# Attention row maxima in groups of two heads instead of four, by way of the value products' PSUM banks

## The chip, the cores and the metric

One core of one Trainium2 chip runs the whole program. The metric is device time in microseconds; of a program on one core that is the time of this core. The five engines are TensorE (PE: matmuls, and PEld its weight loads), VectorE (DVE), ScalarE (ACT), GpSimd (POOL) and SyncE (SP, which here only issues DMAs). Each has its own in-order queue; they meet through semaphores.

## What is computed

A language-model tower of one layer on 8 sequences of 256 tokens, width 256, float32: a quantised embedding table is looked up, attention with 16 heads of 16 and a position bias is added, and then a mixture of experts (64 experts, 6 per token) with a shared part. Only the attention matters here:

```python
q = (x @ Wq.T + bq).reshape(b, s, h, d).transpose(0, 2, 1, 3)
k = (x @ Wk.T + bk).reshape(b, s, h, d).transpose(0, 2, 1, 3)
v = (x @ Wv.T + bv).reshape(b, s, h, d).transpose(0, 2, 1, 3)
scores = jnp.einsum('bhqd,bhkd->bhqk', q, k) / jnp.sqrt(jnp.float32(d))
scores = scores + slopes[None, :, None, None] * dist[None, None]
attn = jax.nn.softmax(scores, axis=-1)
ctx = jnp.einsum('bhqk,bhkd->bhqd', attn, v)
```

## The kernel before

The program has three parts in time. First the table is scanned for its largest values (to about 157 us). Then attention and the gating of the experts run as a software pipeline over the 8 sequences ("batches"), to about 500 us. Last come the experts' matmuls and the sum of their outputs.

**The pipeline.** It is a loop over steps s = -1 to 10, and each step has 16 turns i = 0 to 15. Every engine has its own hand-written `step(s)`, which lists in order what this engine does in each turn, for several batches at once: s is the batch whose scores are made, q = s + 1 the one that is projected to Q, K and V, a = s + 2 the one whose embeddings are quantised and normalised (VectorE, turns 3 to 7), d = s - 1 the one whose context is divided and projected out, x = s - 2 the one that is normalised again and goes to the gate, r = s - 3 the one whose expert slots are chosen and whose rows POOL scatters to memory (12 indirect DMAs a batch).

**Softmax in two passes.** The maximum of each row of scores is wanted before the exponential, and the exponential is wanted with keys on the partitions. So in turn i TensorE makes the scores of head i (L1477) into one of two banks, pS, and VectorE reduces them to negated row maxima, `nmax` (L1116). The scores of turn i wait until the maxima of head i - 2 are there, since the bank is used again. Eight turns later (LAG) TensorE makes the same scores transposed (L1488) into pT; the maximum enters there as one more row (ROWS_B) of the Q matrix, against a row of ones in K, so that it is subtracted by the matmul itself. ScalarE then takes the exponential (L857), and every four heads TensorE multiplies with the values (L1505) into one half of `pC`: half 0 for heads 0 to 7, written in turns 12 and 0, half 1 for heads 8 to 15, written in turns 4 and 8. ScalarE copies half 0 out in turn 1 and half 1 in turn 9 (`context`, L794).

**How the maxima get into that row.** Four heads (MG = 4) make a group g = 0 to 3. `maxima_T` (L1462) transposes the group's 8 columns of `nmax` on TensorE in turns 4, 9, 13 and 0 of the next step (MSLOT), into a free part of the banks pX and pY, which the projections, the context transposes and the output projection use too. One turn later ScalarE copies the 8 x 128 result to `mrows` (L787, two places), and SyncE sends it by DMA to the row of Q (L513). Heads 4g to 4g + 3 are then transposed-scored from turn 4g + 8 on; the first of them waits for the DMA (`max_in`).

**SyncE's queue** also moves the three bfloat16 parts of the next batch's Q and K into their matrices, nine DMAs in turn 8 (after the last transposed scores of the batch before, turn 7) and four in turn 10 (`move_part`, L503; the second set waits for POOL's third part), in order with the row transfers, which come first in their turn. In steps 0, 1, 2 and 7 there is a large padding store as well. **ScalarE's turn 7** holds the two activations that normalise x2 (`rows_out_of`, L807), then the exponential of that turn.

Of the kernel before, what the change touches and what calls it, by code (L numbers as in the profile page):

```python
# [13 lines left out]
P = 128  # L14
# [3 lines left out]
QT = S // P  # L18
# [38 lines left out]
AHEAD = 2  # L57
MG = 4
LAG = 8
PVW = 4  # L60
# [3 lines left out]
NX = 3  # L64
MSLOT = (4, 9, 13, 0)
START, LIMIT, FRESH, WSLOT, EROW = 6, 7, 8, 9, 10
# [7 lines left out]
def tower(nc, ids, table, ts, wqk, wv, wo, bqk, bv, bo, slopes, gate, gbias, experts, sgu, sdown, out):  # L74
    with ExitStack() as ctx:
# [110 lines left out]

        mrows = [sb(f"mrows{i}", [MG * QT, P], BF16) for i in range(2)]
        PT = [sb(f"PT{i}", [P, QT, S]) for i in range(2)]
# [84 lines left out]
        pX, pY = pF  # L273
        p_mT = (pX[:, S:2 * S], pY[:, S:2 * S], pY, pX)
        p_qk = (pX, pY, pX, pY)
# [140 lines left out]
        def on(b):  # L416
            return 0 <= b < B

        def c_head(s, i):

            b, h = (s, i - LAG) if i >= LAG else (s - 1, i + H - LAG)
            return (b, h) if on(b) else None

        def m_group(s, i, later=0):

            if i - later not in MSLOT:
                return None
            g = MSLOT.index(i - later)
            b = s if i > MSLOT[3] + 1 else s - 1
            return (b, g) if on(b) else None  # L430
# [17 lines left out]

        NM = H // MG
        PADDING = (1, 2, 3, 8)  # L450
# [3 lines left out]
        def _(sp):  # L454
# [52 lines left out]
            def step(s):  # L507
                q = s + 1
                for i in range(H):
                    if mg := m_group(s, i, 1):  # L510
                        b, g = mg
                        sp.wait_ge(mrows_ok, b * NM + g + 1)
                        sp.dma_start(Qs[b % 2][ROWS_B:ROWS_C, g * MG:(g + 1) * MG, :].rearrange("p h (t q) -> p (h t) q", q=P),  # L513
                                     mrows[g % 2][:, :]).then_inc(max_in[g], 16)
                    if on(q) and i == 8:
                        if q >= 2:
                            sp.wait_ge(sT_ok, (q - 1) * H)
                        sp.wait_ge(qk32_ok, q * 4 + 2)
# [205 lines left out]
        def _(act):  # L724
# [56 lines left out]
            def maxima(b, g):  # L781
                act.wait_ge(mT_ok, b * NM + g + 1)
                if g >= 2:
                    act.wait_ge(max_in[g - 2], (b + 1) * 16)
                elif b > 0:
                    act.wait_ge(max_in[g + 2], b * 16)
                act.activation(mrows[g % 2][:, :], p_mT[g][0:MG * QT, 0:P], ACT.Copy).then_inc(mrows_ok, 1)  # L787

# [662 lines left out]
        def _(pe):  # L1451
# [8 lines left out]
            def maxima_T(b, g):  # L1460
                pe.wait_ge(max_ok, (b * NM + g + 1) * MG)
                pe.transpose(p_mT[g][0:MG * QT, 0:P], nmax[:, g * MG:(g + 1) * MG, :].rearrange("p h t -> p (h t)"),  # L1462
                             ident[:, :]).then_inc(mT_ok, 1)

            def step(s):
                q, d, x, r = s + 1, s - 1, s - 2, s - 3
                for i in range(H):
# [26 lines left out]
                    if back:  # L1494
                        b, h0 = back
                        pe.wait_ge(exp_ok, b * H + h0 + PVW)
                        if h0 == 0:
                            pe.wait_ge(v_done, 2 * (b + 1))
                        if h0 % (H // 2) == 0 and b > 0:
                            pe.wait_ge(ctx_ok, 2 * b - (1 if h0 == 0 else 0))  # L1500
                        for kt in range(QT):
                            for h in range(h0, h0 + PVW):
                                rows = slice(h % 4 * VW, (h % 4 + 1) * VW)
                                cols = slice(h // 4 % 2 * S, (h // 4 % 2 + 1) * S)
                                ins = pe.matmul(pC[rows, h // 8, cols], V[b % 2][:, kt, h, :], PT[h % NPT][:, kt, :],  # L1505
                                                start=(kt == 0), stop=(kt == QT - 1))
                        ins.then_inc(pv_ok, 1)
                    if i == 0 and on(s - 1):
                        if s >= 2:
                            pe.wait_ge(res_ok, 2 * (s - 2) + 1)  # L1510
                        else:
                            pe.wait_ge(qk32_ok, 7)
                            pe.wait_ge(mrows_ok, 1)
                        maxima_T(s - 1, 3)
                    if i == 1 and on(q):
                        pe.wait_ge(xn_ok, q + 1)
                        if s >= 2:
                            pe.wait_ge(res_ok, 2 * (s - 1))
                        elif s == 1:
                            pe.wait_ge(mrows_ok, 3)  # L1520
                        elif s == 0:
                            pe.wait_ge(v_done, 2)
                        else:
                            pe.wait_ge(consts_ok, 1)
                        transpose2(lambda t: xn[:, t, :], pY, P).then_inc(xnT_ok, 1)
                    if i in (2, 3, 4, 5) and on(q):
                        mm = i - 2
                        if mm == 0:
                            pe.wait_ge(xT_ok, q + 1)
                            if s >= 1:  # L1530
                                pe.wait_ge(mrows_ok, s * NM)
                            elif s == 0:
                                pe.wait_ge(qk32_ok, 3)
                            else:
                                pe.wait_ge(bias_ok, 1)
# [5 lines left out]
                        ins.then_inc(qk_ok, 1)  # L1541
                    if i == 4 and on(s):
                        if not on(q):
                            pe.wait_ge(mrows_ok, s * NM)
                        maxima_T(s, 0)
                    if i in (6, 10) and on(d):
                        pe.wait_ge(ctx_ok, 2 * d + (1 if i == 6 else 2))
                        if i == 6:
                            pe.wait_ge(mrows_ok, min(s * NM + 1, B * NM))
                            if on(q):  # L1550
                                pe.wait_ge(qk32_ok, q * 4 + 3)
                        elif on(x):
                            pe.wait_ge(x2T_ok, 2 * (x + 1))
# [27 lines left out]
                    if i in (9, 11) and on(q):  # L1581
                        t = (9, 11).index(i)
                        if t == 1:
                            pe.wait_ge(v_done, q * 2 + 1)
                            if on(s):
                                pe.wait_ge(mrows_ok, s * NM + 2)
                        elif on(r):
# [6 lines left out]
                        ins.then_inc(v_ok, 1)  # L1594
                    if i == 9 and on(s):
                        if not on(q):
                            pe.wait_ge(prefix_used, r + 1)
                        maxima_T(s, 1)
                    if i == 11 and on(x):
                        pe.wait_ge(x2T_ok, 2 * (x + 1))  # L1600
                        if not on(q):
                            if on(s):
                                pe.wait_ge(mrows_ok, s * NM + 2)
                            else:
                                pe.wait_ge(prefix_used, r + 1)
                        for t in range(QT):
# [4 lines left out]
                    if i == 12 and on(d):  # L1611
                        pe.wait_ge(cn_ok, 2 * d + 2)
                        transpose2(lambda t: cn[:, t, :], pX, P).then_inc(cnT_ok, 1)
                    if i == 13 and on(s):
                        if on(q):
                            pe.wait_ge(v_done, 2 * (q + 1))
                        if on(x):
                            pe.wait_ge(esig_ok, x + 1)
                        maxima_T(s, 2)
                    if i in (14, 15) and on(d):  # L1620
                        t = i - 14
                        pe.wait_ge(cT_ok, d + 1)
                        if t == 1:
                            if on(s):
                                pe.wait_ge(mrows_ok, s * NM + 3)
                            else:
# [162 lines left out]
```

## Time and profile before

| | us |
|---|---|
| median of 3 runs | 844.3 (841.36 to 846.64) |
| the profiled execution | 842.34 |
| its span, first to last instruction | 840.5 |
| TensorE, VectorE, ScalarE, POOL busy | 571.7, 619.7, 423.4, 348.4 |
| mean granted clock of TensorE | 0.917 |

The span is what the profile covers; the execution has 1.8 us more around it. Busy times are sums over parts with different limits, so what bounds the pipeline has to be read from its own stretch, about 180 to 446 us.

### The profile page before, as it was taken

Reading aid. Unit: us, or ns where it says so; the run is one execution under the profiler, and the core shown is the slowest. Engines: PE = TensorE matmul, PEld = TensorE weight load, DVE = VectorE, ACT = ScalarE, POOL = GpSimd, SP = SyncE. Lnnn points to the kernel's source line nnn. Section 1 sums busy time; section 2 is a strip of 40 time slices with the busy share of each in tenths; the row PEclk is TensorE's granted clock in tenths of the full one; section 3 lists DMA queues with packets and bytes.
Section 4 is the critical chain, followed back from the end, with each engine's and each line's share of the span. In section 5 each row is a group of like instructions: output and inputs, shape, how many; then the busy total and the mean of one; then the engine's idle time right before and its main releaser. Section 6 shows DMA issues by size and latency. Waiting matters only on the chain.

```text
span 840.5 us, 16030 instructions
## 1 busy us (share of the span) xinstructions
PE 571.7 (68%) x3937; PEld 450.6 (54%) x3937; DVE 619.7 (74%) x1687; ACT 423.4 (50%) x735; POOL 348.4 (41%) x392
## 2 busy tenths in 40 slices
PE   2040000347789779787886169999999999999982
PEld 1030000234556455555453168888888888888872
DVE  6789999526787999967784665676666667676588
ACT  3577775225566565636452104656555555555310
POOL 7860000122221273653544762555555555555400
PEclk9999999968999898959795569999999999999996
DMA  8999995196953527456611225565766565555396
GB/s 319 410 418 426 425 427 219 27 167 89 171 134 50 69 89 113 88 114 73 192 62 54 101 101 160 167 187 172 219 187 183 169 203 153 162 149 162 102 420 247
DMA packets 71885, 154.96 MB, mean 184 GB/s; under 512 B 10590, under 2 KB 53909, under 8 KB 67974
## 3 DMA queue, kind: packets, MB, share of 16 engines
q1 hardware_dynamic: 55846, 114.67, 47.4%
q0 software_dynamic: 13056, 36.55, 12.0%
q10 hardware_dynamic: 2942, 3.25, 1.1%
q8 instruction: 18, 0.29, 0.2%
q14 instruction: 23, 0.19, 0.1%
HBM read 153.63 MB, written 45.56 MB: 237 GB/s over the span
## 4 chain that ended last, share of the span: by engine, by line
PE 44%; DVE 25%; DMA 13%; issue 7%; ACT 6%; POOL 3%; SPq 1%; ACTq 0%; DVEq 0%; POOLq 0%
PE pT L1673 18%; DMA ring<-in_table 8%; PE pF L1681 7%; DVE ring L954 7%; PE pS L1663 4%; PE pC L1505 3%; DMA ring<-mrows 3%; DVE nmax L1116 3%; POOL xs L665 3%; ACT ring L885 2%; PE pF L1539 2%; PE pF L1456 2%; DVE ring L1442 2%; PE pS L1477 2%; PE pT L1488 1%
## 5 line engine op out<-in xcount | busy, mean ns | idle before, releaser
L714 POOL DMA_INDIRECT ys<-ring x160 | 153.2, 958 | 135.5 <-DVE ring L1399 69.5
L1673 PE MATMUL pT<-ring 128*128 128x128 f32 x1280 | 173.9, 279 | 15.5 <-ACT ring L885 10.4
L1673 PEld LDWEIGHTS pT<-ring 128*128 128x128 f32 x1280 | 155.3, 191 | 27.5 <-ACT ring L885 17.7
L885 ACT ACTIVATE ring<-ring 128x768 f32 x160 | 133.8, 837 | 18.9 <-PE pF L1681 17.1
L1116 DVE TENSOR_REDUCE nmax<-pS 128x2 f32<-128x512 f32 x128 | 87.6, 690 | 63.2 <-PE pS L1477 61.1
L665 POOL DMA_INDIRECT xs<-x,slot_u x96 | 93.2, 971 | 82.2 <-DVE slot_u L1281 53.7
L736 ACT ACTIVATE ring<-ring 128x3072 f32<-128x3072 f32 (+3 forms) x36 | 89.6, 2501 | 40.3 <-DMA ring<-in_table 40.2
L954 DVE TENSOR_TENSOR ring<-ring 128x3072 f32<-128x3072 f32 (+3 forms) x32 | 98.7, 3085 | 10.6 <-ACT ring L736 9.7
L1406 DVE TENSOR_TENSOR ring<-ring,pT 128x128 f32<-128x128 f32 x160 | 45.7, 286 | 75.8 <-ACT ring L870 74.9
L1681 PE MATMUL pF<-ring 128*128 128x256 f32 x320 | 95.7, 381 | 0.3 <-DVE ring L1406 0.3
L870 ACT ACTIVATE ring<-pT 128x128 f32<-128x128 f32 x160 | 44.1, 276 | 98.4 <-PE pT L1673 97.9
L1477 PE MATMUL pS<-ring 102*128 102x256 bf16 x256 | 54.7, 299 | 38.5 <-DVE nmax L1116 27.7
L1456 PE MATMUL pF<-ident,ring 128*128 128x128 f32 x64 | 12.6, 329 | 99.6 <-ACT ring L755 99.1
L1399 DVE TENSOR_SCALAR ring<-pF,ring 128x256 f32<-128x256 f32 x160 | 76.8, 480 | 0.4 <-PE pF L1681 0.4
L857 ACT ACTIVATE ring<-pT 128x512 f32<-128x512 f32 x96 | 56.1, 589 | 34.2 <-PE pT L1488 34.1
L1372 DVE COPY ring<-pS 128x256 f32<-128x256 f32 x160 | 67.0, 419 | 2.1 <-PE pS L1663 0.8
L1456 PEld LDWEIGHTS pF<-ident,ring 128*128 128x128 f32 x64 | 8.9, 171 | 104.3 <-ACT ring L755 99.2
L1488 PE MATMUL pT<-ring 103*128 103x256 bf16 x256 | 54.6, 300 | 12.2 <-DMA ring<-mrows 11.0
L1663 PE MATMUL pS<-ident,ring 128*128 128x128 f32 x320 | 61.0, 273 | 0.8 <-issue 0.6
L1477 PEld LDWEIGHTS pS<-ring 102*128 102x128 bf16 x256 | 24.6, 107 | 56.1 <-DVE nmax L1116 35.8
L1663 PEld LDWEIGHTS pS<-ident,ring 128*128 128x128 f32 x320 | 44.9, 141 | 17.2 <-issue 1.6
L1681 PEld LDWEIGHTS pF<-ring 128*128 128x128 f32 x320 | 48.6, 192 | 0.7 <-DVE ring L1406 0.7
(256 smaller groups left out, 1014.6 us busy)
## 6 DMA issues: line engine op xcount, KB each, us to landing
ring<-in_experts SPq DMA_DIRECT2D x160, 384.0 KB
ring<-in_table SPq DMA_DIRECT2D x30, 1536.0 KB, 15.6
ring<-xs SPq DMA_DIRECT2D x160, 137.0 KB
ring<-parts SPq DMA_DIRECT2D x96, 128.0 KB, 4.9
ring<-ys SPq DMA_DIRECT2D x8, 1536.0 KB, 17.1
xs<-padrow SPq DMA_DIRECT2D x4, 2192.0 KB, 9.5
ys<-ring POOLq DMA_INDIRECT x160
ring<-in_table SPq DMA_DIRECT2D x3, 768.0 KB, 12.2
```

The source lines that it names most:

```text
L665: pool.indirect_dma_start(xs[:, :], bass.IndirectOffsetOnAxis(slot_u[r % NX][:, t, k:k + 1], 0), x2[r % NX][:, t, :], None).then_inc(scat_ ...
L714: pool.indirect_dma_start(ys, bass.IndirectOffsetOnAxis(row_u[:, j:j + 1], 0), y_t[j], None)\
L736: act.activation(rows_in, rows_in, ACT.Abs).then_inc(abs_ok, 1)
L885: act.activation(stage[j % NSTAGE], w_ring[:, bass.ds(slot, WROW)], ACT.Copy).then_inc(staged_ok, 1)
L954: dve.tensor_tensor(flat_rows(wide[:, 0:rows, :]), flat_rows(wide[:, 0:rows, :]), rows_of_chunk(n, rows), ALU.max)\
L1116: dve.tensor_reduce(nmax[:, i, :], pS[i % 2][:, :].rearrange("p (t k) -> p t k", t=QT), AX_X, ALU.max, negate=True).then_inc(max_ok, 1)
L1372: dve.tensor_copy(xT_t[j % 2], pS[j % 2][:, 0:KC * P]).then_inc(tx_ok, 1)
L1399: dve.tensor_scalar(y_t[j], pF[j % 2][:, 0:D], picked[j // PICK][:, j % PICK, 0:1], None, ALU.mult)\
L1477: ins = pe.matmul(pS[i % 2][:, t * S:(t + 1) * S], Qs[s % 2][0:ROWS_B, i, t * P:(t + 1) * P], Ks[s % 2][0:ROWS_B, i, :], start=True, stop= ...
L1663: ins = pe.transpose(pS[j % 2][:, c * P:(c + 1) * P], x_t[j][:, c * P:(c + 1) * P], ident[:, :])
L1673: ins = pe.matmul(pT[j % 2][:, w * P:(w + 1) * P], stage[j % NSTAGE][:, c * 2 * P + w * P:c * 2 * P + (w + 1) * P], xT_t[j % 2][:, c * P:( ...
L1681: pe.matmul(pF[j % 2][:, 0:D], h_t[j % 2], stage[j % NSTAGE][:, 2 * D:3 * D], start=True, stop=True)\
```

## The change

Groups have two heads (MG = 2), so there are eight of them, g = 0 to 7. Group g is transposed in turn 2g + 2 (the last one in turn 0 of the next step), at the end of the turn, and copied and sent one turn later. The transposes go into `pC`: half 0 for groups 0 to 4, half 1 for 5 to 7, while that half is between its copy-out and its next value products. `mrows` has four places. On TensorE the transposes wait for the maxima of the group, for the copy of the group before, and for the half's context copy; the value products wait for the row copies of their half. The waits that kept the old transposes apart from the other users of pX and pY go, and waits on those other users take their place.

```diff
-MG = 4
+MG = 2
-MSLOT = (4, 9, 13, 0)
+MBUF = 4
...
-        mrows = [sb(f"mrows{i}", [MG * QT, P], BF16) for i in range(2)]
+        mrows = [sb(f"mrows{i}", [MG * QT, P], BF16) for i in range(MBUF)]
...
-        p_mT = (pX[:, S:2 * S], pY[:, S:2 * S], pY, pX)
+        p_mT = [pC[:, 0 if (g + 1) * MG < H - PVW else 1, :] for g in range(H // MG)]
...
         def m_group(s, i, later=0):
-            if i - later not in MSLOT:
+            slot = i - later
+            if slot % MG or slot < 0:
                 return None
-            g = MSLOT.index(i - later)
-            b = s if i > MSLOT[3] + 1 else s - 1
+            b, g = (s, slot // MG - 1) if slot else (s - 1, NM - 1)
             return (b, g) if on(b) else None
...
-                                     mrows[g % 2][:, :]).then_inc(max_in[g], 16)
+                                     mrows[g % MBUF][:, :]).then_inc(max_in[g], 16)
...
             def maxima(b, g):
                 act.wait_ge(mT_ok, b * NM + g + 1)
-                if g >= 2:
-                    act.wait_ge(max_in[g - 2], (b + 1) * 16)
+                if g >= MBUF:
+                    act.wait_ge(max_in[g - MBUF], (b + 1) * 16)
                 elif b > 0:
-                    act.wait_ge(max_in[g + 2], b * 16)
-                act.activation(mrows[g % 2][:, :], p_mT[g][0:MG * QT, 0:P], ACT.Copy).then_inc(mrows_ok, 1)
+                    act.wait_ge(max_in[g - MBUF + NM], b * 16)
+                act.activation(mrows[g % MBUF][:, :], p_mT[g][0:MG * QT, 0:P], ACT.Copy).then_inc(mrows_ok, 1)
...
             def maxima_T(b, g):
-                pe.wait_ge(max_ok, (b * NM + g + 1) * MG)
+                pe.wait_ge(max_ok, b * H + (g + 1) * MG)
+                due(pe, mrows_ok, b * NM + g)
+                if b > 0 and (g + 1) * MG < H - PVW:
+                    pe.wait_ge(ctx_ok, 2 * b - 1)
+                elif b > 0:
+                    pe.wait_ge(ctx_ok, 2 * b)
                 pe.transpose(p_mT[g][0:MG * QT, 0:P], nmax[:, g * MG:(g + 1) * MG, :].rearrange("p h t -> p (h t)"),
                              ident[:, :]).then_inc(mT_ok, 1)
...
-                        if h0 % (H // 2) == 0 and b > 0:
-                            pe.wait_ge(ctx_ok, 2 * b - (1 if h0 == 0 else 0))
+                        if h0 % (H // 2) == 0:
+                            if b > 0:
+                                pe.wait_ge(ctx_ok, 2 * b - (1 if h0 == 0 else 0))
+                            pe.wait_ge(mrows_ok, b * NM + ((H - PVW) // MG - 1 if h0 == 0 else NM))
...
-                    if i == 0 and on(s - 1):
...
-                        maxima_T(s - 1, 3)
...
-                    if i == 4 and on(s):
-                        if not on(q):
-                            pe.wait_ge(mrows_ok, s * NM)
-                        maxima_T(s, 0)
...
-                            if on(s):
-                                pe.wait_ge(mrows_ok, s * NM + 2)
...
-                    if i == 9 and on(s):
-                        if not on(q):
-                            pe.wait_ge(prefix_used, r + 1)
-                        maxima_T(s, 1)
...
-                    if i == 13 and on(s):
...
-                        maxima_T(s, 2)
...
+                    if mg := m_group(s, i):
+                        maxima_T(*mg)
```

## Rows read from the trace of the kernel before

**Rows 1.** The page's slices, 21 us each, in tenths: TensorE, VectorE, granted clock.

```profile
PE   2040000347789779787886169999999999999982
DVE  6789999526787999967784665676666667676588
PEclk9999999968999898959795569999999999999996
```

**Rows 2.** Waits of TensorE, 180 to 446 us: in total, times, longest.

```profile
PE pS L1477 <- DVE nmax L1116: 27.7, 21, 3.0
PE pT L1488 <- DMA ring<-mrows: 11.0, 8, 3.2
```

**Rows 3.** Stretches: length, busy PE, PEld, DVE, ACT, POOL; clock; DMA share, GB/s.

```profile
283.44:317.73 34.29, 28.04 (x206) 18.48 (x209) 31.86 (x108) 19.92 (x44) 18.54 (x20) 0.90 0.49 97
317.73:351.20 33.47, 27.96 (x205) 18.48 (x209) 31.10 (x108) 19.86 (x44) 19.11 (x20) 0.91 0.54 99
351.20:388.25 37.05, 33.23 (x203) 20.83 (x202) 27.02 (x101) 18.98 (x44) 17.96 (x20) 0.74 0.50 89
```

**Rows 4.** Timeline of TensorE: turn 12 of steps 1, 3, 5, 6; start, duration, [idle].

```profile
228.45 0.39 PE L1488 MATMUL pT<-ring 103*128 103x256 bf16 x2 [1.84 <-DMA ring<-mrows]
...
293.20 0.39 PE L1488 MATMUL pT<-ring 103*128 103x256 bf16 x2 [1.04 <-DMA ring<-mrows]
...
360.79 0.61 PE L1488 MATMUL pT<-ring 103*128 103x256 bf16 x2 [2.23 <-DMA ring<-mrows]
...
397.77 0.61 PE L1488 MATMUL pT<-ring 103*128 103x256 bf16 x2 [3.15 <-DMA ring<-mrows]
```

**Rows 5.** Timeline: row transfers issued by SyncE, and the last one's reader.

```profile
224.54 0.72 SPq L513 DMA_DIRECT2D ring<-mrows  x1
...
392.14 0.72 SPq L513 DMA_DIRECT2D ring<-mrows  x1
...
435.82 0.65 SPq L513 DMA_DIRECT2D ring<-mrows  x1
...
437.80 0.39 PE L1488 MATMUL pT<-ring 103*128 103x256 bf16 x2 [1.01 <-DMA ring<-mrows]
```

**Rows 6.** Timeline of POOL: the first scatter of step 7.

```profile
428.51 1.04 POOL L665 DMA_INDIRECT xs<-x,slot_u  x1 [14.31 <-DVE slot_u L1281]
```

**Rows 7.** Timeline of VectorE: maxima of head 13, steps 1, 3, 6.

```profile
230.69 1.29 DVE L1116 TENSOR_REDUCE nmax<-pS 128x2 f32<-128x512 f32 x2 [3.35 <-PE pS L1477]
...
295.50 0.69 DVE L1116 TENSOR_REDUCE nmax<-pS 128x2 f32<-128x512 f32 x1 [0.82 <-PE pS L1477]
...
401.64 0.69 DVE L1116 TENSOR_REDUCE nmax<-pS 128x2 f32<-128x512 f32 x1 [4.09 <-PE pS L1477]
```

**Rows 8.** Timeline: SyncE's moves in steps 0 and 6, step 1's first scores.

```profile
198.87 2.53 SPq L503 DMA_DIRECT2D ring<-parts  x4
...
205.17 0.39 PE L1477 MATMUL pS<-ring 102*128 102x256 bf16 x2 [1.43 <-DMA ring<-parts]
...
386.18 5.18 SPq L503 DMA_DIRECT2D ring<-parts  x8
```

**Rows 9.** Timeline: a transpose with what follows it, and ScalarE's copies.

```profile
308.96 0.27 PE L1462 MATMUL pF<-ident,nmax 128*8 128x128 f32 x1
309.07 0.38 PE L1477 MATMUL pS<-ring 102*128 102x256 bf16 x2
...
L787 ACT ACTIVATE mrows<-pF x32: 250/251/268, 187.8 to 435.5; 8x128 bf16<-8x128 f32 x32
```

**Rows 10.** Timeline of ScalarE and TensorE, turns 7 and 8 of step 4.

```profile
312.57 1.08 ACT L807 ACTIVATE x<-emb,rstd 128x256 f32<-128x256 f32 x2
...
315.18 0.39 PE L1477 MATMUL pS<-ring 102*128 102x256 bf16 x2 [2.98 <-DVE nmax L1116]
...
315.83 0.60 ACT L857 ACTIVATE ring<-pT 128x512 f32<-128x512 f32 x1 [2.18 <-PE pT L1488]
...
317.66 0.66 PE L1505 MATMUL pC<-ring,V 128*32 128x256 f32 x4
```

More of the change, by code:

```diff
@@ L422, in c_head @@
             return (b, h) if on(b) else None
+        NM = H // MG
         def m_group(s, i, later=0):
-            if i - later not in MSLOT:
-                return None
-            g = MSLOT.index(i - later)
-            b = s if i > MSLOT[3] + 1 else s - 1
+            slot = i - later
+            if slot % MG or slot < 0:
+                return None
+            b, g = (s, slot // MG - 1) if slot else (s - 1, NM - 1)
             return (b, g) if on(b) else None
@@ L447, in tile_values @@
                 skip_runtime_bounds_check_because="the tile table is clamped to these bounds where it is made")[1]
-        NM = H // MG
         PADDING = (1, 2, 3, 8)
@@ L1507, in step @@
                         ins.then_inc(pv_ok, 1)
-                    if i == 0 and on(s - 1):
[L1509 to L1513, printed above, removed]
-                        maxima_T(s - 1, 3)
                     if i == 1 and on(q):
@@ L1518, in step @@
                             pe.wait_ge(res_ok, 2 * (s - 1))
[L1519 to L1522, printed above, removed]
+                        elif s >= 0:
+                            pe.wait_ge(v_done, 2 * (s + 1))
                         else:
@@ L1529, in step @@
                             pe.wait_ge(xT_ok, q + 1)
-                            if s >= 1:
-                                pe.wait_ge(mrows_ok, s * NM)
-                            elif s == 0:
-                                pe.wait_ge(qk32_ok, 3)
+                            if s >= 2:
+                                pe.wait_ge(res_ok, 2 * (s - 2) + 1)
+                            elif s >= 0:
+                                pe.wait_ge(qk32_ok, 4 * s + 3)
                             else:
@@ L1541, in step @@
                         ins.then_inc(qk_ok, 1)
-                    if i == 4 and on(s):
-                        if not on(q):
-                            pe.wait_ge(mrows_ok, s * NM)
-                        maxima_T(s, 0)
                     if i in (6, 10) and on(d):
@@ L1548, in step @@
                         if i == 6:
-                            pe.wait_ge(mrows_ok, min(s * NM + 1, B * NM))
                             if on(q):
                                 pe.wait_ge(qk32_ok, q * 4 + 3)
+                            else:
+                                pe.wait_ge(res_ok, 2 * (s - 2) + 1)
                         elif on(x):
@@ L1601, in step @@
                         if not on(q):
[L1602 to L1605, printed above, removed]
+                            pe.wait_ge(prefix_used, r + 1)
                         for t in range(QT):
@@ L1613, in step @@
                         transpose2(lambda t: cn[:, t, :], pX, P).then_inc(cnT_ok, 1)
-                    if i == 13 and on(s):
[L1615 to L1618, printed above, removed]
-                        maxima_T(s, 2)
                     if i in (14, 15) and on(d):
@@ L1623, in step @@
                         if t == 1:
-                            if on(s):
-                                pe.wait_ge(mrows_ok, s * NM + 3)
-                            else:
+                            if on(q):
+                                pe.wait_ge(v_done, 2 * (q + 1))
+                            if on(x):
                                 pe.wait_ge(esig_ok, x + 1)
```

## The prediction, made before the changed kernel ran

> **What bounds the kernel now.** I read the slices of the page first, then the waits of TensorE, then the timeline around each long wait. The slices show that neither TensorE nor VectorE is full in the attention part, and that TensorE's granted clock moves between its two levels, 1.2 and 2.4 GHz, there [rows 1]. The waits say whom TensorE waited for between 180 and 446 us: VectorE's row maxima, 27.7 us in 21 waits, and the row of copied maxima on its way by DMA, 11.0 us in 8 waits [rows 2]. Three stretches, each from turn 8 of a step to turn 8 of the next (steps 3 to 6), show two regimes. In the two of 34.29 and 33.47 us VectorE is busy 31.86 and 31.10 us, so it is the bound but for 2.4 us each. The third takes 37.05 us with VectorE busy only 27.02 us: TensorE is busy 33.23 instead of 27.96 us for the same work, because its clock is 0.74 instead of 0.91 [rows 3].
>
> Five of the eight waits are at turn 12 of a step, where scores^T of head 4 need the second group of maxima. Four of them are listed: 1.84, 1.04, 2.23, 3.15 us in steps 1, 3, 5, 6 [rows 4]; step 4 repeats step 3 (1.05), and the other three, 0.47 + 0.17 + 1.01 us, are in the last batch. After the waits of 1.84 and 1.04 us TensorE goes on at full speed (0.39 us for a pair of matmuls). After 2.23 and 3.15 us the pair takes 0.61 us: the clock has fallen to the lower level, and in step 5 it stays there to the next step, which is the 37.05 us stretch.
>
> What the transfer costs depends on what SyncE issued before it. The last one, with nothing ahead, was issued at 435.82 and its reader started at 437.80: 1.98 us. Behind the moves of the next batch's Q and K parts it was 3.91 us (224.54 to 228.45) and 5.63 us (392.14 to 397.77) [rows 4, 5].
>
> From 428.51 us on POOL's scatters are back to back, and the end of attention follows them, not TensorE [rows 6]. What is gained before that moves the whole rest forward one for one; what is gained after it is hidden.
>
> **The change, part by part.**
>
> *The lead of the rows.* Before, group 1 (heads 4 to 7) was transposed at turn 9 and read at turn 12. After it, the group of heads 2g and 2g+1 is transposed at the end of turn 2g+2 and read at turn 2g+8, so nearly six turns instead of three. The rows of head 4 leave at turn 6 and are issued ahead of the Q and K moves of turn 8, not behind them. Even at 5.63 us they are there before turn 12. So the five waits at turn 12 go. What is late next:
>
> - Step 1: nothing. VectorE sat idle 3.35 us behind the wait [rows 7]; the full 1.84 us is gained: 1.8.
> - Steps 3 and 4: VectorE, which was idle only 0.82 us there in step 3 [rows 7]; step 4 repeats it with 0.84. Gain 0.8 each: 1.6.
> - Step 5: the wait (2.23 us) and the fall of the clock. From TensorE: 37.05 - 2.23 - (33.23 - 27.96) = 29.55 us. From VectorE: 27.02 busy + the 2.4 us that it keeps in the full steps = 29.4 us. Both say 29.5; I take a gain of 7.0 of the 7.5, since smaller waits will fill some of it.
> - Step 6: VectorE idles 4.09 us there [rows 7]. The new order puts heads 6 and 7 at turn 9 on SyncE, behind nine moves. They took from 386.18 on, nine at 5.18/8 us each [rows 8]. The issue of heads 4 and 5 now goes first, after ScalarE's copy in turn 7, which I place at 387.0; with 0.7 us for it the moves start at 387.7 and end near 393, counting a pause for their inputs. At 5.63 us the rows land at 398.5. Head 6 would be ready at turn 14: the wait of 3.15 us began at 394.62, and in step 1 turn 14's reductions began 2.2 us after turn 12's start [rows 4, 7], so about 397.2. A wait of 1.3 us stays. Gain 3.4 of up to 4.7.
> - Step 7: 0.4 for the first of its three waits.
>
> *SyncE's queue in step 0.* The second set of moves, at 198.87, started right after the row transfer that waited for the copy of turn 9, and step 1 then waited 1.43 us for the moves [rows 8]. Now the row transfer of turn 6 stands before the first nine moves: I place it at 191.4 to 192.1, nine moves end at 197.3, then 0.7 us for the next row transfer, and the second set starts at 198.0. Gain 0.8, at most 1.4, at least nothing.
>
> *Added on TensorE:* 32 transposes. At full clock the scores behind one start 0.11 us after it [rows 9]; at the lower clock I allow twice that. Each new wait on the maxima of head i-1 is one that the scores of turn i+1, next in TensorE's queue, made anyway; the waits for the context copies and for the previous row copy are on ScalarE instructions one to three turns old. In steps bound by VectorE the transposes hide behind its reductions, and if that cover goes they cost 0.9 us a step. In steps 0, 1, 5, 6, 7, where TensorE leads after turn 12, two extra ones fall in that stretch: 5 x 2 x 0.11 to 0.22 = 1.1 to 2.2 us.
>
> *Added on ScalarE:* 32 copies at 0.25 us [rows 9], 1 us a step of 34, where it is busy 19.9 [rows 3]. The new place that matters is turn 7. ScalarE's copy there waits for TensorE's transpose at the end of turn 6, which waits for the maxima of head 5, and behind it in the queue stand two x2 activations (1.08 us, at 312.57 in step 4) and the exponentials that end at 316.43. With the copy first they end at 315.18 + 0.1 + 0.3 + 0.3 + 1.1 + 0.6 = 317.6; their reader, the value products, started at 317.66 [rows 10]. So it just fits in steps 3 to 5. In step 6 it does not: +0.3 us. Added costs together I put at 2.3 us. The bounds are 1.1 (transposes alone) and 16.6 (32 x 0.52 us, a transpose and a copy each time in series); I take the low part because in every steady step either VectorE or an idle ScalarE covers them.
>
> *Added on the DMA side:* 32 issues of 0.65 to 0.72 us on SyncE [rows 5], 2.9 us a step on a queue that otherwise waits; with 2 heads each transfer holds half the data. That a row transfer took 1.98 us alone and 5.63 in company says that the wait ahead, not the size, sets it. The Trainium skill's page "DMA: Bandwidth & Descriptors", in its anatomy of one DMA, gives a fixed cost of about 2 us whatever the size, so splitting buys nothing per transfer; were the 32 added ones served one after another, the sum would be 64 us worse. The trace agrees with the size of the fixed cost (1.98 us), not with the series.
>
> *Four copy places, the other banks:* reuse is four groups back instead of two, eight turns either way. No price. The waits taken from the projections and the context transposes were for copies already made: no row shows TensorE waiting there. Nothing gained.
>
> **Sum.** 0.8 + 1.8 + 1.6 + 7.0 + 3.4 + 0.4 = 15.0, less 2.3, is 12.7 us. The profiled execution took 842.3 us (span 840.5), so 829.6 by its own time. The median of the three runs is 844.3, 2.0 above; 844.3 - 12.7 = 831.6 us is my forecast, with 826 to 836 of its own.
>
> **Rivals.**
>
> A. *Waits go, the clock falls all the same.* TensorE idles up to 2.98 us before turn 7 in the steps bound by VectorE, and runs the next turns at the lower clock [rows 10]; a step could carry that to its end without any DMA wait. Against: in steps 3 and 4 it did recover, with 1.04 us idle at turn 12. Then 5.0 us of step 5 and 1.1 of step 6 don't come: 844.3 - 6.6 = 837.7 us.
>
> B. *The late transfer only changes place.* Heads 6 and 7 go out behind nine moves, heads 8 and 9 behind the other four. If ScalarE's turn 7 is later than I place it, all moves slide, and turn 14 waits over 2 us in steps 5 and 6 with the same fall of the clock: 10.4 us lost, 844.3 - 2.3 = 842.0 us. For it: 5.63 us in step 6. Against: two more turns of slack. The same page of the Trainium skill, on queues, rings and completion order, says that a DMA engine takes its queue's descriptors in ring order, so a small row transfer stands behind the moves issued before it; the trace agrees, 5.63 against 1.98 us [rows 4, 5].
>
> C. *Slower: the head of ScalarE's queue at turn 7.* The margin worked out above is 0.1 us. If the value products of turn 8 wait some 1 us or more at the lower clock, after 2.98 us of idleness, the clock may not recover, and steps 1 to 4 look like step 5. Price 37.05 - 33.47 = 3.6 us in each of four, 14.4; step 5's 7.0 us is lost, leaving 5.7 gained: 844.3 + 14.4 - 5.7 = 853.0 us. Below about 1 us of extra wait it costs only itself. Against: ScalarE's share of a step is 58%, and the exponentials were early by over 1 us.
>
> **How the numbers follow.** Forecast 0.58, A 0.20, B 0.14, C 0.08. About 1% (8.4 us: below 835.9, above 852.7) is what a measurement of this kernel tells from no change. Faster by over 1%: most of the forecast's share and a little of A, 0.60. Within: the rest of A, B and a part of C, 0.33. Slower: 0.07. The range goes from 824 (added costs near nothing, all of the 1.3 us in step 6 and the 7.5 in step 5 gained, and a fall of the clock less in step 7) to 841.5, which holds A and the near half of B.
>
> **What would show it.** Right: no DMA wait at turn 12; the stretch of step 5 at some 30 us with clock near 0.9; steps 3 and 4 shorter by 0.8 with VectorE idle below 0.3 us at turn 13; 64 transposes, 64 copies, 64 row transfers; the first scatter of the last chain near 416 instead of 428.51. Wrong: a clock of 0.75 in any step; waits for row transfers at turn 14 or 0 over 2 us; value products of turn 8 waiting for exponentials.

## The result, and the profile after

The changed kernel takes 840.64 us (median of 20 runs, 836.50 to 843.63); the kernel before, run beside it, 846.43 us (20 runs, 840.43 to 863.35). The ratio is 0.994, with an interval of 0.992 to 0.996: faster by some 5 us, within 1% of before, where 12.7 us were forecast. All ratios leave out the runs that lie more than 1.5% above the fastest of their kernel (4 of these 20 of the kernel before); medians and ranges are of all runs. The two profiled executions are equal: 842.69 us (span 840.9, granted clock 0.916) against 842.34 (span 840.5, 0.917). What differs is the spread, 7 us against 23.

One correction to the text ahead: it says nine moves in turn 8. It is eight, as its own row shows ("x8", [rows 8]), and four later: twelve a batch.

The slices of the changed kernel, to be laid beside [rows 1]:

```profile
PE   2040000345898787798796169999999999999982
DVE  6789999525768999998675665666766666676588
PEclk9999999967799998989875569999999999999997
```

Slice 10 (189 to 210 us) has fallen from 8 to 7 in the clock and slice 11 from 9 to 7; slice 18 (357 to 378 us, in step 5) has risen from 5 to 8, and slice 21 (420 to 441 us) has fallen from 9 to 7. So something was lost early, something gained later. To place it I took from both timelines the start of the first Q and K projection of each step, and for the end the first scatter of step 7, which everything after follows:

| step | 0 | 1 | 2 | 3 | 4 | 5 | 6 and 7, to the scatter | sum |
|---|---|---|---|---|---|---|---|---|
| before | 25.88 | 29.91 | 30.44 | 34.61 | 34.22 | 40.70 | 50.03 | 245.8 |
| after | 32.33 | 29.91 | 29.96 | 33.81 | 33.68 | 33.85 | 52.25 | 245.8 |
| difference | +6.4 | 0 | -0.5 | -0.8 | -0.5 | -6.9 | +2.2 | 0 |

In these two executions 8.7 us are gained in steps 2 to 5, and as much is lost in two places, step 0 and the end. Neither loss was forecast.

The first one, by the timeline of the changed kernel:

```profile
193.42 0.38 PE L1468 MATMUL pC<-ident,nmax 128*4 128x128 f32 x1 [3.52 <-DVE nmax L1117]
...
193.84 0.27 ACT L788 ACTIVATE mrows<-pC 4x128 bf16<-4x128 f32 x1 [3.94 <-PE pC L1468]
194.13 0.59 SPq L514 DMA_DIRECT2D ring<-mrows  x1
194.77 5.21 SPq L504 DMA_DIRECT2D ring<-parts  x8
...
200.02 0.67 SPq L514 DMA_DIRECT2D ring<-mrows  x1
...
206.24 0.61 PE L1494 MATMUL pT<-ring 103*128 103x256 bf16 x2 [3.12 <-DMA ring<-mrows]
...
209.67 0.61 PE L1483 MATMUL pS<-ring 102*128 102x256 bf16 x2 [1.76 <-DMA ring<-parts]
...
398.37 0.39 PE L1494 MATMUL pT<-ring 103*128 103x256 bf16 x2 [1.60 <-DMA ring<-mrows]
...
400.88 0.63 PE L1483 MATMUL pS<-ring 102*128 102x256 bf16 x2
...
408.81 0.44 SPq L496 DMA_DIRECT2D xs<-padrow  x1
409.30 1.93 SPq L514 DMA_DIRECT2D ring<-mrows  x1
...
419.09 0.39 PE L1494 MATMUL pT<-ring 103*128 103x256 bf16 x2 [3.37 <-DMA ring<-mrows]
```

And SyncE's moves in step 0 of the kernel before:

```profile
188.96 5.17 SPq L503 DMA_DIRECT2D ring<-parts  x8
```

Read it from the top. TensorE's transpose of heads 4 and 5 waits 3.52 us for VectorE's maxima, ScalarE's copy waits for the transpose, and SyncE's row transfer for the copy. The eight moves of turn 8, which were ready, stand behind it in SyncE's queue: they start at 194.77 instead of 188.96, 5.8 us late. The next row transfer, of heads 6 and 7, follows them at 200.02 and is read at 206.24, 6.2 us later: TensorE waits 3.12 us at turn 14 of step 0, and 1.76 us more for the second set of moves when step 1's scores begin.

The second loss is at the end. At turn 14 of step 6 a wait of 1.60 us stays (1.3 was forecast), but here the clock falls behind it: a pair takes 0.39 us at 398.37 and 0.63 at 400.88. Split at ScalarE's row copy of step 6's last group, at 408.12 and 407.90, the last column of the table is two stretches, steps 6 and 7:

```profile
378.48:408.12 29.64, 25.14 (x194) 16.97 (x195) 21.19 (x79) 16.78 (x40) 14.21 (x15) 0.94 0.58 92
408.12:428.51 20.39, 15.57 (x131) 9.62 (x131) 17.04 (x74) 10.83 (x25) 3.84 (x5) 0.83 0.46 139
```

```profile
376.48:407.90 31.42, 27.57 (x198) 18.12 (x199) 23.87 (x92) 17.72 (x43) 19.42 (x21) 0.89 0.60 116
407.90:428.73 20.83, 14.96 (x115) 9.94 (x117) 15.64 (x65) 10.51 (x25) 3.40 (x5) 0.80 0.43 133
```

The first pair is the kernel before, the second the changed one. Step 6 is 1.8 us longer and not 3.4 shorter: its last 9.53 us, from the end of that wait on, run at a clock of 0.64. (For VectorE the split is not clean: it runs 92 instructions in this stretch against 79 before.) Then step 7's first row transfer goes out at 409.30, right behind the padding store at 408.81, and its reader waits 3.37 us, until 419.09, 9.8 us after the issue.

The stretches, first step 0, then three from turn 8 to turn 8, with the columns of [rows 3]:

```profile
182.90:215.30 32.40, 21.89 (x123) 13.49 (x123) 18.34 (x33) 14.68 (x34) 5.48 (x6) 0.71 0.52 82
...
289.54:323.46 33.92, 27.22 (x206) 17.83 (x205) 32.46 (x108) 20.41 (x49) 18.45 (x20) 0.95 0.53 98
323.46:357.05 33.59, 28.13 (x207) 18.79 (x206) 32.12 (x108) 20.54 (x49) 18.13 (x20) 0.91 0.56 99
357.05:387.51 30.46, 27.70 (x207) 18.84 (x206) 27.58 (x103) 20.07 (x49) 18.00 (x20) 0.91 0.63 109
```

The last three answer to [rows 3] one by one. The third is 30.46 us at a clock of 0.91, where before had 37.05 at 0.74. The first two hardly moved (34.29 to 33.92, 33.47 to 33.59), because VectorE, the bound, is itself busy 0.6 and 1.0 us longer with the same 108 instructions; the last section says on what.

And TensorE's waits, beside [rows 2]:

```profile
PE pC L1468 <- DVE nmax L1117: 15.6, 10, 3.5
PE pS L1483 <- DVE nmax L1117: 13.6, 15, 2.4
...
PE pT L1494 <- DMA ring<-mrows: 8.1, 3, 3.4
```

The wait for maxima (27.7 us before) has only moved partly to the new transposes, 15.6 + 13.6 us. Waits for row transfers: 8.1 us in 3 instead of 11.0 in 8. None is at turn 12, as forecast; but three long ones remain, and behind each of them the clock is low.

### The profile page after: what moved, and what is told of

It is laid out like the page before. It is cut to its first block, busy times and chain, and to the rows that moved or that the text cites. A ratio compares the mean times of both kernels' runs of the same rounds, so it can differ in the third digit from the quotient of the medians.

```text
span 840.9 us, 16277 instructions
## 1 busy us (share of the span) xinstructions
PE 572.5 (68%) x3969; PEld 452.2 (54%) x3969; DVE 622.4 (74%) x1687; ACT 429.0 (51%) x767; POOL 346.9 (41%) x392
## 4 chain that ended last, share of the span: by engine, by line
PE 45%; DVE 26%; DMA 12%; issue 6%; ACT 6%; POOL 3%; SPq 1%; ACTq 0%; DVEq 0%; POOLq 0%
PE pT L1656 18%; DMA ring<-in_table 8%; PE pF L1664 7%; DVE ring L955 7%; PE pS L1646 4%; DVE nmax L1117 3%; POOL xs L666 3%; PE pC L1513 3%; ACT ring L886 2%; DMA ring<-mrows 2%; PE pS L1483 2%; DMA ring<-parts 2%; DVE ring L1443 2%; PE pF L1457 2%; PE pT L1494 1%
## 5 line engine op out<-in xcount | busy, mean ns | idle before, releaser
L1483 PE MATMUL pS<-ring 102*128 102x256 bf16 x256 | 55.1, 301 | 25.6 <-DVE nmax L1117 13.6
L858 ACT ACTIVATE ring<-pT 128x512 f32<-128x512 f32 x96 | 55.7, 584 | 12.7 <-PE pT L1494 12.1
L1664 PEld LDWEIGHTS pF<-ring 128*128 128x128 f32 x320 | 48.6, 192 | 0.7 <-DVE ring L1407 0.7
## 6 DMA issues: line engine op xcount, KB each, us to landing
ring<-in_table SPq DMA_DIRECT2D x30, 1536.0 KB, 15.6
```

What stands on the lines that cost most here:

```text
L1483: ins = pe.matmul(pS[i % 2][:, t * S:(t + 1) * S], Qs[s % 2][0:ROWS_B, i, t * P:(t + 1) * P], Ks[s % 2][0:ROWS_B, i, :], start=True, stop= ...
L1664: pe.matmul(pF[j % 2][:, 0:D], h_t[j % 2], stage[j % NSTAGE][:, 2 * D:3 * D], start=True, stop=True)\
```

## The experiments

The theory after reading the traces: the lead of the rows does what was forecast, and two neighbours on SyncE's queue take the gain back, the moves of step 0 and the padding store of step 7. The rivals: the gain never came from the lead; the added instructions cost it; or SyncE's queue in the steady steps is too full. Each time is a median, each ratio is to the kernel before run on the same chip. The changed kernel was not run again beside them, so "under the changed kernel" sets its 840.64 us against runs of another series; the ratios to before, 0.992 to 0.996 for the changed kernel, are the safer comparison.

**e1, the moves of step 0 go first.** In step 0 alone SyncE issues the eight moves ahead of the row transfer of turn 7.

```diff
+                    if i == 7 and s == 0:
+                        first_moves(q)
                     if mg := m_group(s, i, 1):
...
-                    if on(q) and i == 8:
+                    if on(q) and i == 8 and s:
+                        first_moves(q)
```

> The changed kernel with one thing moved: in step 0 alone SyncE issues the nine Q and K moves before the row transfer of turn 7, not after it. Theory 1 (order in SyncE's queue): in the changed kernel that transfer waited for a copy at 193.84, so the moves began at 194.77 instead of 188.96, the transfer of heads 6 and 7 left at 200.02 behind them and head 6 waited 3.12 us for it, then step 1's first scores 1.76 us for the last moves, all of it at the lower clock; with the moves first, they begin near 189, both waits fall below 1 us and the first projection of step 1 comes near 209 instead of 215.3; the median is 5 to 6.5 us below the changed kernel's. Rival (the 32 extra transposes and copies slow step 0 by themselves): step 0 stays at 32 us, change under 1 us.

Measured: 834.37 us (832.18 to 836.86), ratio 0.986 (0.982 to 0.991), 6.3 us under the changed kernel. Its queue and its step 0:

```profile
188.39 5.22 SPq L504 DMA_DIRECT2D ring<-parts  x8
193.84 3.56 SPq L526 DMA_DIRECT2D ring<-mrows  x2
```

```profile
182.30:208.70 26.40, 19.83 (x123) 12.59 (x123) 18.46 (x33) 14.23 (x35) 5.68 (x6) 0.81 0.58 101
208.70:237.05 28.35, 25.13 (x189) 16.34 (x189) 20.36 (x40) 18.26 (x44) 5.76 (x6) 0.94 0.74 136
```

Step 0 is 26.4 us again instead of 32.4, with no wait for rows at turn 14, and step 1 is 28.35 us, 1.6 below the 29.91 of before: there the forecast 1.8 of the turn 12 wait appears. So the first loss is the order on SyncE's queue in one step, and it is worth 6.3 us; the interval of the ratio lies clear of the changed kernel's.

**e2, the padding store of step 7 goes later** (turn 12 instead of turn 2).

```diff
-                    if i == 2 and s + 1 in PADDING:
+                    if i == (12 if s == 7 else 2) and s + 1 in PADDING:
```

> The changed kernel with the padding store of step 7 issued in turn 12 instead of turn 2. Theory 1 (the small transfer stands behind the store issued 0.5 us before it): the rows of heads 0 and 1, issued at 409.30 right after the 2.2 MB store of 408.81, landed near 419; without the store ahead they land within 4 us, the wait of 3.37 us at turn 8 of step 7 goes, and step 7's first scatter comes 3 to 4 us earlier; median 2.5 to 4 us below the changed kernel's. Rival (the transfer is late because the scatters fill the DMA engines): the wait stays over 2 us, change under 1 us.

Measured: 837.80 us (834.58 to 840.50), ratio 0.990 (0.987 to 0.994), 2.8 us under the changed kernel.

```profile
374.75:423.35 48.60, 40.66 (x330) 26.86 (x331) 39.69 (x156) 28.86 (x70) 22.80 (x26) 0.93 0.47 102
```

The last stretch is 48.6 us instead of 52.25, at a clock of 0.93 instead of 0.85, and the wait at turn 8 of step 7 is gone; step 0 still takes 32.36 us. Step 6 stays as it was (31.18 us), and step 7 takes 17.42 us instead of 20.83, at a clock of 1.00 instead of 0.80. So the trace puts 3.4 us on the store in step 7. The medians say 2.8, but the intervals of the two ratios overlap, so that size is not firm.

**e3, four heads at a time in the new layout** (turns 4, 8, 12 and 0, the new banks and four places): the change without its smaller groups.

```diff
-MG = 2
+MG = 4
```

> The changed kernel with MG = 4: the new banks, four places and turns 4, 8, 12, 0, but four heads a group, 32 transposes, copies and transfers, and no transfer between turn 5 and turn 9 on SyncE. Theory 1 (queue order, not the count of instructions, is what the change lost in steps 0 and 7): step 0 is as short as before (26 us), since no row transfer stands before the nine moves; the transfer of heads 4 to 7 still goes behind them, so turn 12 waits 0 to 3 us in steps 1, 3 to 6; step 7 has no wait over 1 us at turn 8. Median within 3 us of the changed kernel, 3 to 6 us below the kernel before. Rival (the lead of six turns is what matters): turn 12 waits as before, a step with the low clock to its end as in step 5 of before, median as before (within 2 us).

Measured: 845.76 us (841.48 to 856.93), ratio 1.000 (0.997 to 1.003).

```profile
PE pT L1494 <- DMA ring<-mrows: 12.5, 7, 3.6
```

```profile
182.90:208.95 26.05, 19.48 (x119) 12.33 (x119) 18.43 (x33) 13.71 (x31) 5.46 (x6) 0.81 0.58 101
208.95:245.30 36.35, 31.10 (x184) 19.18 (x184) 20.61 (x41) 17.72 (x40) 5.60 (x6) 0.77 0.57 106
245.30:283.00 37.70, 32.31 (x196) 20.98 (x196) 26.05 (x68) 19.60 (x45) 6.48 (x8) 0.77 0.56 103
```

Step 0 is short here too: the row transfer ahead of its moves is that of turn 5, and none follows until turn 9. But the waits are those of before (12.5 us in 7), and two steps run at a clock of 0.77 and take 36 to 38 us instead of 29 to 30. The layout alone gives nothing within what can be told; so by this run what the change gives comes from the pairs.

**e4, ScalarE issues the row transfers on its own queue.** Nothing stands in front of them there, nor they in front of the moves.

```diff
                 act.activation(mrows[g % MBUF][:, :], ...).then_inc(mrows_ok, 1)
+                act.wait_ge(mrows_ok, b * NM + g + 1)
+                act.dma_start(Qs[b % 2][ROWS_B:ROWS_C, ...], mrows[g % MBUF][:, :]).then_inc(max_in[g], 16)
```

> The changed kernel with the 64 row transfers issued by ScalarE, each right after its own copy, on ScalarE's DMA queue instead of SyncE's. Theory 1 (order in SyncE's queue): the moves of step 0 begin near 189 again and no row stands behind moves or the padding store, so the waits for row transfers at turns 14 and 8 (3.12, 1.60, 3.37 us) all fall below 0.5 us and the landing takes about 2 us; ScalarE pays some 0.3 to 0.7 us for each of 64 issues, hidden in most turns; median 5 to 10 us below the changed kernel's. Rival (the DMA engines are full at these times, whatever the queue): landings of 5 us and more remain behind the moves and the store, and the median is within 2 us of the changed kernel's or above it.

Measured: 839.69 us (837.61 to 851.55), ratio 0.994 (0.991 to 0.997). That is the changed kernel's time, and a miss: 5 to 10 us less were expected. The three waits for rows of the changed kernel (3.12, 1.60 and 3.37 us) are gone as expected; the trace shows two things that took the gain:

```profile
197.98 0.60 SPq L496 DMA_DIRECT2D xs<-padrow  x1
...
199.41 0.62 ACTq L785 DMA_DIRECT2D ring<-mrows  x1
...
206.63 0.61 PE L1492 MATMUL pT<-ring 103*128 103x256 bf16 x2 [2.37 <-DMA ring<-mrows]
...
L785 ACTq DMA_DIRECT2D ring<-mrows x64: 617/617/747, 185.3 to 436.2; - x64
```

```profile
PE pC L1511 <- ACT ring L856: 15.8, 14, 2.1
```

SyncE, no longer held back, sends step 1's padding store at 197.98, right behind the moves, where e1 sends it at 208.35. The rows of heads 8 and 9, issued on the other queue at 199.41, are read at 206.63, 7.2 us later, and TensorE waits 2.37 us for them in turn 0 of step 1. And each issue occupies ScalarE for 617 ns, which TensorE now feels at the value products, 15.8 us in 14 waits: rival C's place. So the second queue took away the waits behind moves and store on one queue, but did not carry a small transfer past a store in every place, and it costs the engine that issues. The Trainium skill's page "DMA: Bandwidth & Descriptors", section "Issuing engines are not separate DMA queues", says that transfers of all issuing engines run on the same 16 DMA engines; the trace agrees, 2.37 us of wait from another queue. How the 2.37 us divide between moves and store, and the lost gain between this wait and ScalarE's issues, was not tried.

**b2, the kernel before once more**, one profiled execution, to see whether its long step 5 belongs to the kernel or to the execution.

> The kernel before, profiled a second time. Theory 1 (the fall of the clock to the end of a step is a thing of single executions): another step than step 5, or none, is long in this profile; the waits at turn 12 are there all the same, 1 to 3 us each. Rival (it belongs to step 5): the step from its first projection of step 5 to that of step 6 takes 40 us again, the others 30 to 35.

It took 848.76 us.

```profile
209.90:247.70 37.80, 30.96 (x184) 18.97 (x184) 20.56 (x41) 17.90 (x40) 5.61 (x6) 0.77 0.55 102
...
346.96:381.90 34.94, 28.17 (x202) 18.04 (x202) 31.33 (x108) 19.71 (x45) 20.25 (x22) 0.90 0.53 99
```

```profile
229.97 0.61 PE L1488 MATMUL pT<-ring 103*128 103x256 bf16 x2 [3.58 <-DMA ring<-mrows]
```

The long step is step 1 this time (37.80 us, clock 0.77, behind a wait of 3.58 us at turn 12), and step 5 is an ordinary 34.94. So the 6.9 us gained in step 5 are no fixed cost of step 5. The three profiles with rows in fours (before twice, e3) have a step at a clock of 0.77 or lower, behind a wait at turn 12, in 1, 1 and 2 places of steps 1 to 5. The seven with pairs (the changed kernel, e1, e2, e4, e5, e6, e7) have none: in their 35 steps 1 to 5, from projection to projection, the lowest clock is 0.86.

**e5, both orders together** (e1 and e2).

> The changed kernel with both reorders: moves first in step 0, padding store of step 7 in turn 12. Theory 1 (two separate losses): the gains of the two runs alone, 6.3 and 2.8 us, add up; median 831 to 832.5, and step 0 26 us, step 7 without a wait of over 1 us at turn 8. Rival (both gains lie beside the same later bound): no better than 834.

Measured: 832.54 us (832.11 to 835.07), ratio 0.989 (0.984 to 0.994).

```profile
182.30:209.30 27.00, 20.21 (x123) 12.82 (x123) 18.54 (x33) 14.33 (x35) 5.47 (x6) 0.78 0.56 96
...
368.90:419.20 50.30, 42.25 (x330) 28.11 (x331) 39.61 (x156) 29.02 (x70) 22.82 (x26) 0.90 0.45 98
```

It is 8.1 us under the changed kernel, where 6.3 + 2.8 = 9.1 would be the sum; by the ratio, whose interval is wide on this chip, the sum can be neither confirmed nor excluded. The time is within 1 us of the 831.6 forecast for the change, but not by the forecast's terms, as told below: step 6 still has its wait at turn 14 (1.63 us) and the low clock behind it.

**e6, the rows of heads 6 and 7 between the moves.** As e5, and in steps 1 to 6 only three of the eight moves go in turn 8, the other five behind the row transfer of turn 9.

```diff
-                    if on(q) and i == 8 and s:
-                        first_moves(q)
+                    if on(q) and i in (8, 9) and s:
+                        first_moves(q, i - 8)
```

> As the run with both orders, and in steps 1 to 6 only the first three moves go in turn 8, the other five after the row transfer of turn 9. Theory 1: in step 6 that transfer stands behind three moves instead of eight, and the wait of 1.6 to 2 us at turn 14 of step 6 goes; median 1 to 2 us below the run with both orders. Rival (the wait is hidden by VectorE and by the scatters): within 0.7 us of it, or above it where the moves come late for the next step's first scores.

Measured: 832.28 us (831.38 to 833.04), ratio 0.988 (0.983 to 0.992), e5's time within what can be told.

```profile
PE pS L1491 <- DMA ring<-parts: 14.1, 7, 9.3
```

```profile
236.03 0.39 PE L1491 MATMUL pS<-ring 102*128 102x256 bf16 x2 [1.74 <-DMA ring<-parts]
```

The row waits shrink from 1.8 us to 0.6, and the moves, now later, are waited for by the next step's first scores (1.74 us at 236.03; seven waits instead of one). The equal time hides two effects. Step 6, from its first projection to its last row copy, in e5 and then in e6:

```profile
368.89:400.33 31.44, 27.56 (x198) 18.26 (x199) 23.80 (x91) 17.72 (x43) 19.45 (x21) 0.89 0.60 116
```

```profile
372.53:400.37 27.84, 24.58 (x198) 16.64 (x199) 23.48 (x90) 17.60 (x43) 16.77 (x18) 1.00 0.60 119
```

Without the wait at turn 14 (0.21 us is left) step 6 keeps the full clock and takes 3.6 us less. But it begins 3.6 us later, because of the new waits in the steps ahead. To split the moves in step 6 alone was not tried.

**e7, the transposes doubled**, 64 more on TensorE, each just before its twin on the same bank, on the changed kernel.

```diff
+                pe.transpose(p_mT[g][0:MG * QT, 0:P], nmax[...], ident[:, :])
                 pe.transpose(p_mT[g][0:MG * QT, 0:P], nmax[...], ident[:, :]).then_inc(mT_ok, 1)
```

> The changed kernel with each of the 64 transposes of the maxima done twice, 64 more on TensorE. The 32 that the change added were priced at 0.11 to 0.22 us each where nothing hides them. Theory 1 (they are nearly free): 64 more cost 0 to 3 us over the changed kernel's 840.6. Rival (each in the chain from maxima to scores costs its full 0.27 us and more): 10 us or more.

Measured: 842.18 us (835.82 to 846.99), ratio 0.997 (0.993 to 1.001): 1.5 us over the changed kernel for 64, which would be 0.8 us for the 32 that the change added. The intervals of the two ratios overlap, and their far ends would allow some 8 us for the 64. The rival's 10 us or more is excluded, the forecast's price is not; and the run prices the instruction alone, not the waits or the copy of a further group.

## Why the forecast was right in its mechanism and wrong in its size

The step that failed first and most is the one under "SyncE's queue in step 0". It reckoned with the row transfer of turn 7 leaving at 191.4 and gave a gain of 0.8 us, "at least nothing". It left at 194.13, since the copy waited 3.94 us for a transpose that itself waited 3.52 us for maxima, and the step lost 6.4 us. There is an asymmetry that I had not looked for: in steps 1 to 6 the moves wait for the scores^T of the batch before anyhow, in step 0 they have no such wait (the code has it for q >= 2 only), so only there does a late transfer ahead of them hold ready work back. That is rival B's mechanism, a late transfer that changes place with a wait over 2 us at turn 14, but I had put it in steps 5 and 6. e1 shows both the place and the size.

The second step that failed is step 6's "gain 3.4 of up to 4.7". It let 1.3 us of wait stay and took the fall of the clock as gone with the rest. The wait that stayed (1.60 us) was enough: the 9.53 us behind it ran at 0.64, and the step became 1.8 us longer. In e6, where the wait is gone, step 6 is 3.6 us shorter.

Two of the signs of being wrong that the prediction names came true, a clock under 0.75 (0.71 in step 0) and a wait for rows of over 2 us at turn 14.

By the other terms:

- Step 1, 1.8 forecast: 1.6 in e1; in the changed kernel's own profile 0. This execution's step 1 ran at a clock of 0.88, where e2's, which began as late, ran at 0.94 and took 28.5 us.
- Steps 3 and 4, 0.8 each: 0.8 and 0.5 by the table. The wait at turn 12 is gone and VectorE is not idle at head 13 (0.82 us before, [rows 7]); it gives part of the time back by being slower itself.
- Step 5, 7.0: 6.9 by the table, 6.6 from turn 8 to turn 8, with the clock at 0.91. Right for the execution it was read from; but b2 shows it to belong to single executions. This is how the change would narrow the runs' spread from 23 to 7 us. The medians say the same: before's is 4 us above its profiled execution, the changed kernel's 2 us below, and these 6 us are the whole measured gain. That slower executions of before hold more such steps is what this suggests, and e3 fits: its profiled execution, 852.97 us where its median is 845.76, has two of them. No profile of before over 849 us was read.
- Step 6, 3.4: -1.8. The wait came nearly as worked out: 1.60 us for 1.3, and 394.62 + 2.2 is 396.8, not 397.2, which would have given 1.7. Its effect on the clock was missed. The -1.8 itself is of these two executions: in b2, behind an ordinary step 5 and with a wait of 3.24 us, step 6 of the kernel before takes 31.19 us, so against that one the change neither gains nor loses in step 6.
- Step 7, 0.4: -0.4. What was missing was a row of SyncE's other work: a padding store in turn 2 of step 7, one issue ahead of a row transfer that leaves turns earlier than its forerunner did. e2 puts 3.4 us on it in the trace.
- Added costs, 2.3: no run sizes them. e7 makes 0.8 us the likely price of the 32 transposes, without excluding 2.3. The copies were not tried by themselves. The fixed cost of about 2 us that the prediction cites is given in the Trainium skill for DMAs that GpSimd issues; for SyncE's row transfer the trace has 1.98 us, and the sum used neither.
- Rival C stayed away. In step 4 the exponentials end at 323.02, and the value products start at 323.46 with no wait for them:

```profile
321.29 0.27 ACT L788 ACTIVATE mrows<-pC 4x128 bf16<-4x128 f32 x1 [2.80 <-PE pC L1468]
321.46 1.08 ACT L808 ACTIVATE x<-emb,rstd 128x256 f32<-128x256 f32 x2
322.45 0.57 ACT L858 ACTIVATE ring<-pT 128x512 f32<-128x512 f32 x1
...
323.46 1.94 PE L1513 MATMUL pC<-ring,V 128*32 128x256 f32 x16
```

In step 6 they waited 1.14 us, 0.99 before. Long sums of this wait come only in e4, with ScalarE's issues, not with its copies.

With its two neighbours put right (e5) the change gives 832.54 us against a forecast of 831.6. That it is so near is in part luck. Between the profiled executions 10.2 us are gained of the 12.7 (842.34 to 832.11), of which 7.1 are step 5, a loss of that one execution; and step 6, forecast with 3.4, is still 1.8 us longer than before. The ratio of e5, 0.989, says 9 us of 845, with 5 to 14 in its interval. The difference from the median of before on that chip, 852.75, is larger because 10 of its 17 runs there lay over 851 us.

## What to carry to other kernels

A wait placed on an in-order issuing queue costs whatever stands ready behind it: check the queue's order step by step, the first and the last ones above all, since these lack waits or have extra stores that the steady ones have not. When a transfer is moved forward, list what now stands directly ahead of it. A second issuing queue took three waits away here and brought a new one behind a store, and each issue cost its engine 617 ns. Do not price a wait by its length alone: with one of 1.6 us, left over at turn 14 of step 6, and the clock that fell behind it the step took 3.6 us more than without it. And a cost found in one profiled execution may belong to that execution: one more profile of the kernel before showed that the same loss moves from step to step.

## What the runs showed of the hardware

**The arrival of a small transfer.** The same kind of transfer, of 1 or 2 KB, was read 1.98 us after its issue with nothing ahead [rows 5], 6.2 us behind eight moves (200.02 to 206.24), and 9.8 us behind a padding store (409.30 to 419.09).

**The clock after a wait.** TensorE's waits of 3.58 us (b2, step 1), 3.12 (changed kernel, step 0) and 2.23 us [rows 4] were followed by the lower level nearly up to the next step's projection, at mean clocks of 0.53, 0.50 and 0.53; that of 3.15 us for some 3 us only, and those of 1.04 and 1.84 us not at all. The length alone does not decide it. In e3, waits of 2.01 and 1.61 us at turn 12 were followed by some 16.4 us at mean clocks of 0.58 and 0.59, and one of 2.07 us by the full clock; in b2 one of 2.10 us was followed by 12 us at 0.87. The place in the step repeats better than the length: at turn 14 of step 6 waits of 1.37, 1.60, 1.63 and 1.68 us (e2, the changed kernel, e5, e1) were each followed by 9.5 us at 0.64. Why that place is so sensitive stays open.

**VectorE beside POOL.** VectorE's time in the stretch that begins in step 4 rose by 1.0 us with the same count of instructions. By the groups of that stretch, in the kernel before and then in the changed one:

```profile
L1059 DVE TENSOR_SCALAR ring<-ring,nmaxq,scale 128x256 f32<-128x256 f32 x2 | 0.8, 460 | 0.0
```

```profile
L1060 DVE TENSOR_SCALAR ring<-ring,nmaxq,scale 128x256 f32<-128x256 f32 x2 | 1.8, 955 | 0.0
```

One pair of instructions carries it: 955 instead of 460 ns. The timeline of the changed kernel there:

```profile
349.77 2.31 POOL L674 TENSOR_TENSOR ring<-ring,parts 128x512 f32<-128x512 f32 x2
350.40 1.83 DVE L1060 TENSOR_SCALAR ring<-ring,nmaxq,scale 128x256 f32<-128x256 f32 x2
```

The pair lies beside POOL's two products. In the kernel before it came later against them, at the end of one and the start of the next, and took 0.84 us. In the stretch before this one it takes 1.84 us in the kernel before and 2.37 in the changed one, beside such products both times; that is the other half microsecond. The Trainium skill's page "SBUF — State Buffer", section "SBUF: two separate sides", says that these two engines have a port pair in common, held by one instruction at a time; the trace fits: such a pair takes 0.73 us in step 2 of the kernel before (at 244.11), where POOL is between two products, and up to 2.54 us beside them (changed kernel, at 189.37). No experiment moved the one against the other, so the cause is argued, not shown.
